# K projected channel-major and scattered by DMA from SBUF to SBUF; attention in pairs of heads, with filler products between the maxima

## The chip, the cores and the metric

The kernel runs on all 8 cores of one Trainium2 chip in one launch. Each core does its share with no exchange between cores. The metric is device microseconds of the slowest core.

## The reference

The input x has shape (2, 1024, 256), float32, with a condition vector of 64 per batch entry. Four layers follow each other:

```
L0: h = x * (cond @ norm_w.T + 1) * rsqrt(mean(x^2) + eps); u = h @ up_w.T; val, gate = split(u)
    h = val * gelu(gate); per-token int8 rounding of h; ternary down_w; x = h @ down_w.T + x
L1: adapter with generated weights Wd + 0.1*dWd(cond), Wu + 0.1*dWu(cond):
    x = x + relu(x @ Wd.T + bd) @ Wu.T + bu
L2: a = gamma * rmsnorm(x) + beta;  q, k, v = a @ W_q.T, a @ W_k.T, a @ W_v.T   (16 heads of 16)
    x = x + alpha * (softmax(q k^T / 4) v) @ W_o.T;  then a swiglu layer with rmsnorm, FF = 1024
L3: layer norm, weight, bias, + tanh(cond @ lin_w.T + lin_b)
```

The change lies in L2's projections and its attention.

## The kernel before

Each batch entry has four cores. A core computes L0 and L1 and the K and V projections for all 1024 tokens of its batch entry, and Q, attention and everything behind it for its own 256 tokens (2 tiles of 128; the host puts them first). Each engine has its queue written out by hand in program order; semaphores join them.

**Float32 by halves.** A product of float32 accuracy is three passes in the float32r format: high times high, low times high, high times low (`passes`). For the scores the passes are stacked in the contraction instead: a head's slot of 64 rows holds Q as high, low, high, zeros and K as high, high, low, and one row of ones in K against the negated row maximum in Q (row `RANK`). So one product of 64 rows gives the score, less the maximum in the second pass. Two heads, a pair, lie in rows 0 to 63 and 64 to 127 of the stacks `QS` and `KS` (8 pairs).

**Token tiles.** From L1 on the tokens go in three sub-blocks `SUBS`: 4, 2 and 2 tiles. The chain for each is `turn_x1`, `adapter_down`, `relu`, `adapter_up`, `x2`, `squares2` and rstd, `normed`, `turn_normed`, `affine`, `input_halves`, `project`. The chain of the last two sub-blocks runs between the projections of the earlier ones.

**Projections.** `project(n)` gives K and V of one token tile in one PSUM bank, tokens on the partitions; unit 1 is Q. ScalarE copies K's high half twice and V once (`projected`), VectorE writes the low half (`projected_low`). `KT` holds them token-major with the 64-element slot of each head; GpSimd fills the ones and zeros. TensorE then turns Q and K: 20 steps `turn` of 4 transposes (4 for Q, 16 for K), each followed by a copy into `QS` or `KS` on ScalarE (one on VectorE). SP starts the last weight loads (W_o, gate and hidden, out) when seven projections are done.

**Maxima.** The softmax maximum of a query row is taken first: TensorE computes 128 rows by 512 scores of one head into one bank (a unit of kind M: 512 keys of one query tile, or 256 keys of both), VectorE reduces it (line 906). There are 64 such units, 8 per pair of heads; units use two banks (later three) in turn. 24 of them stand ahead of the first exponential, among the turns of K. When a pair's maxima are complete, `negate` writes the negated maximum into `QT` and a T unit turns Q again, with a ScalarE copy into `QS`.

**Attention steps.** Four groups of four heads, 16 steps each. A step is one head and 256 keys: at every second step TensorE makes the scores of two heads (four products of 64 rows by 256 columns, line 1342), ScalarE takes one exponential of 128x512 per step (line 659) in four banks in turn, and after four steps `weigh` multiplies with V (16 products into bank 7, line 1231). The remaining 40 M units and the T, O and W units (turn of the output, turn for W_o) are spread over the steps. Each engine walks the same list from `attention_plan`.

Behind it come the W_o projection, the feed-forward, the last norm and the output.

## Time and profile before

| what | value |
|---|---|
| time, median of 3 runs (lowest, highest) | 234.06 us (232.29, 234.53) |
| profiled execution, slowest core (core 3) | span 231.8 us; spans of all cores 222.0 to 231.8 us |
| time of the runs less that span | 2.3 us at the median |
| busy, TensorE products / weight loads | 202.7 us (87%) / 146.0 us (63%) |
| busy, VectorE / ScalarE / GpSimd | 142.6 us (62%) / 107.2 us (46%) / 59.2 us (26%) |
| DMA | 28.42 MB, mostly in the first 95 us and from 131 to 148 us |

The profiled execution's own time is given by its span of first to last instruction; the runs are timed with what lies around it, so they are some 2 us longer. Products are pipelined and their ends modelled, so a busy TensorE need not be at its peak. The profile is that of the slowest core.

### The profile page before, as it was taken

The page shows a single profiled execution, that of the slowest core. Times are in us where ns is not written, and L with a number is a line of the kernel's source. Part 1 is how long each engine was busy: PE and PEld are TensorE (multiplying, and loading weights), DVE is VectorE, ACT ScalarE, POOL GpSimd, SP SyncE. Part 2 cuts the span into 40 slices and gives each one's busy share as a digit, 9 for nine tenths or more (in the row PEclk, how much of TensorE's full clock was granted, in tenths as well). Part 3 has the DMA queues.
Part 4 walks back from the last instruction along what each step waited for, and adds up shares of the span by engine and source line. Part 5 has one row for each costly group of instructions (what it writes and reads, how often), then busy time and mean ns, then how long its engine had stood idle before and what let it go on. Part 6 is the DMA issues. An engine that isn't in the chain of part 4 may idle for free.

```text
span 231.8 us, 3871 instructions; the slowest of 8 cores (222.0 to 231.8 us)
## 1 busy us (share of the span) xinstructions
PE 202.7 (87%) x1529; PEld 146.0 (63%) x1529; DVE 142.6 (62%) x265; ACT 107.2 (46%) x217; POOL 59.2 (26%) x60
## 2 busy tenths in 40 slices
PE   4953799999999996997599989999999997989990
PEld 3931677766665762785488657666565644559990
DVE  2622599276757571999746876778988821046554
ACT  2124622162221420356367656568868798622110
POOL 1002000022001301644250250029999500010003
PEclk9977599999999997999899997999999999999998
DMA  4999999999879996000000089100000000000001
GB/s 93 240 203 277 238 384 273 353 297 301 253 95 338 342 324 234 3 0 0 0 3 0 13 190 322 69 0 0 3 1 3 0 3 0 3 0 0 3 0 45
DMA packets 7937, 28.42 MB, mean 123 GB/s; under 512 B 1008, under 2 KB 2480, under 8 KB 5616
## 3 DMA queue, kind: packets, MB, share of 16 engines
q1 hardware_dynamic: 7920, 28.19, 41.9%
q8 instruction: 12, 0.20, 0.3%
q14 instruction: 5, 0.04, 0.1%
HBM read 27.92 MB, written 0.26 MB: 122 GB/s over the span
## 4 chain that ended last, share of the span: by engine, by line
PE 55%; DMA 16%; DVE 15%; ACT 7%; issue 3%; SPq 2%; POOL 1%; POOLq 0%; DVEq 0%; ACTq 0%
PE PS L1019 11%; DMA ring<-in_genT 9%; DMA RAW<-in_upT 8%; PE PS L980 7%; PE PS L1184 6%; PE PS L1231 6%; PE PS L1386 5%; PE PS L1152 4%; PE PS L1038 4%; DVE NM L906 3%; ACT PT L659 3%; PE PS L1342 3%; PE PS L1060 2%; DVE wuL L694 1%; ACT QTS L566 1%
## 5 line engine op out<-in xcount | busy, mean ns | idle before, releaser
L906 DVE TENSOR_REDUCE NM<-PS 128x1 f32<-128x512 f32 (+1 forms) x64 | 41.4, 685 | 10.7 <-PE PS L1184 10.6
L659 ACT ACTIVATE PT<-PS 128x512 f32<-128x512 f32 x64 | 33.9, 618 | 4.9 <-PE PS L1342 4.7
L1019 PE MATMUL PS<-upH,HH 128*128 128x512 f32 x64 | 23.3, 447 | 7.3 <-ACT upH L551 4.6
L1184 PE MATMUL PS<-KS,QS 64*128 64x256 f32 (+1 forms) x96 | 24.5, 374 | 1.4 <-DVE NM L906 0.9
L559 ACT ACTIVATE HID<-PS,st 128x512 f32<-128x512 f32 x16 | 10.9, 688 | 30.6 <-PE PS L1019 23.9
L383 POOL TENSOR_SCALAR st<-st 128x4 f32<-128x4 f32 (+2 forms) x8 | 1.5, 192 | 87.4 <-ACT junk L475 29.1
L813 DVE SCALAR_TENSOR_TENSOR HID<-PS,st,HID 128x512 f32<-128x512 f32 x16 | 11.9, 747 | 18.0 <-PE PS L1019 18.0
L1019 PE MATMUL PS<-upH,HL 128*128 128x512 f32 x64 | 21.0, 411 | 0.0
L1019 PE MATMUL PS<-upL,HH 128*128 128x512 f32 x64 | 20.9, 409 | 0.0
L1038 PE MATMUL PS<-ring,cond 128*32 128x256 f32 x256 | 17.6, 400 | 3.0 <-DMA ring<-in_genT 3.0
L1184 PEld LDWEIGHTS PS<-KS,QS 64*128 64x128 f32 x96 | 13.6, 192 | 9.8 <-issue 5.8
L1019 PEld LDWEIGHTS PS<-upH,HH 128*128 128x128 f32 x64 | 11.7, 204 | 12.8 <-ACT upH L551 6.1
L1231 PE MATMUL PS<-PT,VS 128*32 128x256 f32 x256 | 17.1, 385 | 1.5 <-ACT OTS L647 1.1
L1342 PE MATMUL PS<-QS,KS 64*128 64x256 f32 x128 | 17.1, 311 | 0.9 <-ACT PT L659 0.9
L1019 PEld LDWEIGHTS PS<-upH,HL 128*128 128x128 f32 x64 | 13.0, 203 | 3.2
L1342 PEld LDWEIGHTS PS<-QS,KS 64*128 64x128 f32 x128 | 11.9, 185 | 4.5 <-ACT PT L659 2.5
L1019 PEld LDWEIGHTS PS<-upL,HH 128*128 128x128 f32 x64 | 12.5, 197 | 3.4 <-DVE upL L723 0.4
L1038 PEld LDWEIGHTS PS<-ring,cond 128*32 128x32 f32 x256 | 7.1, 112 | 10.3 <-DMA ring<-in_genT 4.5
L566 ACT ACTIVATE QTS<-PS 128x1024 bf16<-128x1024 bf16 x8 | 8.2, 1024 | 11.1 <-PE PS L1050 11.1
L1231 PEld LDWEIGHTS PS<-PT,VS 128*32 128x32 f32 x256 | 6.8, 109 | 7.4 <-ACT PT L659 2.8
L542 ACT ACTIVATE KS<-PS 128x512 fp32r<-128x512 f32 x15 | 8.8, 597 | 5.3 <-PE PS L1152 5.1
L723 DVE TENSOR_TENSOR upL<-RAW,upH 128x1024 fp32r<-128x1024 f32 x4 | 4.9, 1224 | 10.2 <-ACT upH L551 10.2
(195 smaller groups left out, 417.8 us busy)
## 6 DMA issues: line engine op xcount, KB each, us to landing
ring<-in_genT SPq DMA_DIRECT2D x16, 1024.0 KB, 10.4
RAW<-in_upT SPq DMA_DIRECT2D x4, 512.0 KB, 12.3
ghRaw<-in_ghT SPq DMA_DIRECT2D x4, 512.0 KB, 10.1
XTR<-in_xT SPq DMA_DIRECT2D x2, 512.0 KB, 15.2
X<-in_x SPq DMA_DIRECT2D x2, 512.0 KB, 20.0
downRaw<-in_downT SPq DMA_DIRECT2D x1, 1024.0 KB, 21.3
ooRaw<-in_outT SPq DMA_DIRECT2D x1, 1024.0 KB, 13.4
qkvRaw<-in_qkvT SPq DMA_DIRECT2D x1, 768.0 KB, 11.0
```

The lines of the kernel that those rows point to most:

```text
L559: nc.scalar.activation(HID[:, t % 2, half * W:(half + 1) * W], PS[:, (2 * u) % 3, :], ACT.Gelu, scale=rs0[:, t:t + 1]).then_inc(gelu_made, 1)
L566: nc.scalar.activation(QTS[:, v % 2, :, :].rearrange("p f n -> p (f n)"), PSB[:, 0:FF], ACT.Copy).then_inc(qt_read, 1)
L659: nc.scalar.activation(PT[:, e % PTS, :], PS[:, EXP_BANKS[e % 4], :], ACT.Exp, scale=0.25).then_inc(exp_made, 1)
L813: nc.vector.scalar_tensor_tensor(h, PS[:, (2 * u + 1) % 3, :], rs0[:, t:t + 1], h, ALU.mult, ALU.mult).then_inc(hid_made, 1)
L906: nc.vector.tensor_reduce(dst, src, AX.X, ALU.max, negate=True).then_inc(s1_read[bank], 1)
L980: mm = nc.tensor.matmul(dst, stationary[a], moving[b_], start=(first and n == 0), stop=(last and n == 2))
L1019: mm = nc.tensor.matmul(PS[:, n % 3, :], (HH, HL)[a][c][:, k, cols], (upH, upL)[b_][:, k, w:w + W], start=(a, b_, k) == (0, 0, 0), stop=(b ...
L1038: mm = nc.tensor.matmul(PS[32 * j:32 * j + 32, 4 + d // PIECES, 0:D], cond2[:, 32 * e:32 * e + 32], ring[:, d % RING, first:first + D], st ...
L1184: mm = nc.tensor.matmul(PS[:, bank, cols], QS[rows, p, P * a:P * a + P], KS[rows, p, keys], start=True, stop=True)
L1231: mm = nc.tensor.matmul(PS[32 * h:32 * h + 32, 7, 0:OWN], VS[:, kt, 4 * g + h, :], PT[:, (4 * J + h) % PTS, OWN * kk:OWN * kk + OWN], star ...
L1342: mm = nc.tensor.matmul(PS[:, EXP_BANKS[(e + j) % 4], OWN * kk:OWN * kk + OWN], KS[rows, p, P * kt:P * kt + P], QS[rows, p, :], start=True ...
L1386: mm = nc.tensor.matmul(PS[:, 5 + f % 3, OWN * vg:OWN * vg + OWN], (ghH, ghL)[a][:, k, ws], (A5H, A5L)[b_][:, k, :], start=(a, b_, k) == ( ...
```

## The change

**K.** `project` now gives K with channels on the partitions: the stationary operand is a 128-column half of the K weights, the moving one the tokens. For sub-block 0 there are two K units (the two halves), for sub-blocks 1 and 2 one each; V has units of two tiles, Q one. The order is K, K, V, Q, V, K, V, K, V. ScalarE copies the high half to `KH`, VectorE writes the low half `KL`. The K weights' columns are reordered while GpSimd splits them, so that the heads of a pair fall into two halves. SP scatters `KH` twice and `KL` once to the rows of `KS` that lie 4 apart: six transfers per sub-block, each of 128 partitions to 16 rows and 8 pairs. The order in a slot is now four rows per dimension: high, low or high, high or low, one. GpSimd fills all of `KS` with ones beforehand (four memsets, each when its ring slot is free), in place of `KT`'s. The 16 turns of K, their copies, and `KT` are gone; the four of Q go one after the other.

**Attention.** A maximum unit now has both heads of a pair, two banks and one reduce over 128x1024 (32 units for 64). 20 of them stand ahead of the exponentials (8 pairs' chunk of 512 keys each, and the rest of the first two pairs), 12 beside. Ahead of the exponentials each one after the first four is followed by three filler products of 512 columns into bank 7, whose result isn't used. A step is a pair of heads and 256 keys: one exponential of 128x1024 over two banks, with two places of two banks in turn; there are 8 steps in a group. A T unit turns two pairs at once, at the last step of the group before. M units have one place of two banks beside the exponentials, the others a second one.

**Waits.** The first maxima wait for the scatter of sub-block 0, the later ones for those of 1 and 2. The weight loads on SP stand behind the scatters and wait for all nine projections. GpSimd's splits of the feed-forward weights no longer wait for the turns of K.

```diff
-Q_UNIT = 1
-PROJ_BANKS = (5, 7, 3, 5, 7, 5, 7, 4, 6)
-TURNS = (("Q", 0, 0, 2, 0, 0), ("K", 0, 0, 1, 1, 1), ("K", 0, 1, 1, 0, 0), ("K", 4, 0, 2, 5, 0),
...
-EXP_BANKS = (4, 5, 6, 3)
+PROJ = (("K", 0, 0, 0), ("K", 0, 1, 1), ("V", 0, 0, 5), ("Q", 0, 0, 7), ("V", 0, 2, 5),
+        ("K", 1, 0, 7), ("V", 1, 4, 5), ("K", 2, 0, 4), ("V", 2, 6, 6))
+TURNS = ((0, 0, 0), (2, 1, 1), (4, 0, 0), (6, 1, 1))
+EXP_BANKS = (3, 5)
+PLACES = (2, 0)
 EARLY = 2
-AHEAD = 2
+AHEAD = 6
...
+    turn = [("T", g, 0, 0) for g in range(GRP)]
+    steps = [[m[2][:1], m[2][1:], [], m[3][:1], [], m[3][1:], [], turn[1:2] + m[4][:1]],
+             [[], m[4][1:] + [("O", 0, 0, 0)], [], m[5][:1], [], m[5][1:], [], turn[2:3] + m[6][:1]],
+             [[], m[6][1:] + [("O", 1, 0, 0)], [], m[7][:1], [], m[7][1:], [], turn[3:]],
+             [[], [("W", 0, 0, 0)], [], [("O", 2, 0, 0)], [], [], [], []]]
+def unit_place(n):
+    if n < BESIDE:
+        return n % 2
+    return int(KINDS[n] == "M")
...
-            sp.wait_ge(proj_mm, 7)
+            def scatter_keys(u):
+                first, n = SUBS[u]
+                tokens = slice(P * first, P * (first + n))
+                made = (2, 4, 5)[u]
+                sp.wait_ge(ks_ones, RING)
+                for part, (src, sem_) in enumerate(((KH, high_made), (KL, low_made))):
+                    sp.wait_ge(sem_, made)
+                    for r in ((0, 1), (2,))[part]:
+                        for j in range(2):
+                            sp.dma_start(KS[SLOT * j + r:SLOT * j + SLOT:4, :, tokens].bitcast(F32),
+                                         src[:, j, tokens].bitcast(F32)).then_inc(k_in[u], 16)
+            for u in range(NS):
+                scatter_keys(u)
+            sp.wait_ge(proj_mm, len(PROJ))
...
+            def key_ones(s):
+                gp.wait_ge(gen_mm, 2 * PIECES - RING + s + 1)
+                nc.gpsimd.memset(KS[:, 2 * s:2 * s + 2, :].bitcast(F32), 1.0).then_inc(ks_ones, 1)
+            for s in range(RING - 1):
+                key_ones(s)
             gp.wait_ge(ld_qkv, 16)
-            halves(qkvH[:, :, :], qkvL[:, :, :], qkvRaw[:, :, :]).then_inc(qkvw_ready, 1)
+            for k in range(KD):
+                hi, lo = (w[:, k, 0:D].rearrange("c (j d p) -> c j d p", j=2, d=DH) for w in (qkvH, qkvL))
+                halves(hi, lo, qkvRaw[:, k, 0:D].rearrange("c (p j d) -> c j d p", j=2, d=DH))
+            halves(qkvH[:, :, D:], qkvL[:, :, D:], qkvRaw[:, :, D:]).then_inc(qkvw_ready, 1)
+            key_ones(RING - 1)
...
-            gp.wait_ge(turn_mm, len(TURNS))
...
             projected(0)
+            projected(1)
             x1_high(3)
-            query_high()
+            projected(2)
+            projected(3)
             affine(1)
             relu(2)
-            projected(2)
-            projected(3)
-            squares2(2)
             projected(4)
             projected(5)
+            squares2(2)
             turned(0)
-            affine(2)
             projected(6)
             turned(2)
+            affine(2)
...
+                for s in range(8):
+                    e = 8 * g + s
+                    act.wait_ge(s2_mm, 2 * e + 2)
+                    if e % 2 == 0 and e >= PTS:
+                        act.wait_ge(pv_mm, e // 2 - 1)
+                    bank = EXP_BANKS[e % 2]
+                    nc.scalar.activation(PT[:, e % PTS, :], PS[:, bank:bank + 2, :].rearrange("p b n -> p (b n)"),
+                                         ACT.Exp, scale=0.25).then_inc(exp_made, 1)
...
             relu_low(2)
             input_halves(1)
-            projected_low(2)
             x2(2)
-            projected_low(3)
-            projected_low(4)
+            projected_low(5)
             normed(2)
-            projected_low(5)
             turned(1)
+            turned(3)
...
+            units(first_units[:1])
             input_halves(2)
-            units(first_units[:2])
-            projected_low(6)
-            units(first_units[2:4])
+            units(first_units[1:2])
             projected_low(7)
...
+            def fill(count, bank):
+                for _ in range(count):
+                    nc.tensor.matmul(PS[:, bank, :], qkvH[:, 1, 0:P], qkvH[:, 0, 0:W], start=True, stop=True)
...
             project(0)
+            project(1)
             turn_x1(3)
-            project(Q_UNIT)
+            project(2)
+            project(3)
             turn_normed(1)
             adapter_down(2)
-            project(2)
-            project(3)
+            project(4)
             adapter_up(2)
-            project(4)
             project(5)
             turn(0)
             turn(1)
-            turn_normed(2)
             project(6)
             turn(2)
-            turned_stacks(1)
+            turn(3)
+            turn_normed(2)
+            turned_stacks(len(TURNS) - 1)
+            pe.wait_ge(k_in[0], 96)
             units(first_units[:2])
             project(7)
...
+            project(8)
+            units(first_units[2:])
+            pe.wait_ge(low_made, 4)
+            for n, u in enumerate(ahead_units + second_units + last_units):
+                if n == len(ahead_units):
+                    pe.wait_ge(k_in[1], 96)
+                if n == len(ahead_units + second_units):
+                    pe.wait_ge(k_in[2], 96)
+                units([u])
+                fill(3, 7)
             units(before)
```

## Rows read from the trace of the kernel before

**Rows 1.** Windows, core 3: length, busy (count) of five engines, clock, DMA share, GB/s.

```profile
116.50:131.80 15.30, 14.72 (x86) 12.32 (x84) 9.98 (x24) 10.32 (x27) 5.39 (x9) 0.98 0.01 2
131.80:155.00 23.20, 22.35 (x117) 14.86 (x116) 16.38 (x29) 14.27 (x28) 3.17 (x3) 0.93 0.51 148
155.00:199.90 44.90, 41.87 (x471) 25.26 (x470) 28.68 (x55) 37.61 (x76) 27.12 (x17) 1.00 0.01 2
199.90:231.80 31.90, 25.76 (x187) 22.91 (x183) 15.90 (x42) 6.04 (x18) 2.66 (x6) 0.97 0.03 9
...
135.00:145.00 10.00, 9.37 (x48) 6.47 (x46) 6.79 (x13) 6.47 (x12) 3.15 (x3) 0.83 0.93 268
```

**Rows 2.** Windows of line 906 alone, the reduces of the maxima: VectorE busy (count).

```profile
131.80:155.00 23.20, 14.91 (x23) 0.93 0.51 148
155.00:199.90 44.90, 26.52 (x42) 1.00 0.01 2
```

**Rows 3.** Groups of instructions by form: busy us, mean ns, idle before, releaser.

```profile
L659 ACT ACTIVATE PT<-PS 128x512 f32<-128x512 f32 x64 | 33.9, 618 | 4.9 <-PE PS L1342 4.7
L906 DVE TENSOR_REDUCE NM<-PS 128x1 f32<-128x512 f32 x32 | 21.1, 686 | 6.1 <-PE PS L1184 6.1
L1152 PE MATMUL PS<-identF,KT 128*128 128x128 f32 x64 | 10.9, 303 | 0.0
L820 DVE TENSOR_REDUCE st<-HID 128x1 f32<-128x1024 f32 x8 | 9.7, 1219 | 0.2
L542 ACT ACTIVATE KS<-PS 128x512 fp32r<-128x512 f32 x15 | 8.8, 597 | 5.3 <-PE PS L1152 5.1
L566 ACT ACTIVATE QTS<-PS 128x1024 bf16<-128x1024 bf16 x8 | 8.2, 1024 | 11.1 <-PE PS L1050 11.1
```

**Rows 4.** Timeline, merged runs of one instruction: start, length of the whole run.

```profile
156.91 1.88 DVE L906 TENSOR_REDUCE NM<-PS 128x2 f32<-128x512 f32 x3
194.79 4.03 ACT L659 ACTIVATE PT<-PS 128x512 f32<-128x512 f32 x8 [0.58 <-PE PS L1342]
```

**Rows 5.** The chain that ended last, 116 to 134 us: start, length.

```profile
118.86 1.45 PE PS L980 x12
...
120.33 1.09 ACT QT L533 x2
121.42 0.92 ACT A L510 x2
...
125.15 0.70 DVE X L771
...
128.00 1.34 DVE XN L779 x2
...
130.05 1.39 PE PS L980 x6
...
131.87 0.43 PE PS L1184 x2
```

**Rows 6.** Timeline around GpSimd's split of the qkv weights and its memset of VS.

```profile
89.92 1.93 PE L1038 MATMUL PS<-ring,cond 128*32 128x256 f32 x16 [2.05 <-DMA ring<-in_genT]
93.32 3.52 POOL L393 TENSOR_TENSOR qkvL<-qkvRaw,qkvH 128x1536 fp32r<-128x1536 f32 x1
93.42 3.70 DVE L694 TENSOR_TENSOR wuL<-wu,wuH 128x256 fp32r<-128x256 f32 x1
97.04 0.68 DVE L762 TENSOR_TENSOR RL<-R,RH 128x512 fp32r<-128x512 f32 x1
102.64 2.34 POOL L422 MEMSET VS<- 128x2048 f32 x1
```

**Rows 7.** Timeline of the SP queue, four weight loads issued.

```profile
131.84 3.06 SPq L359 DMA_DIRECT2D ghRaw<-in_ghT  x4
```

**Rows 8.** TensorE's timeline in the last group of attention steps, without maxima.

```profile
190.33 1.07 PE L1231 MATMUL PS<-PT,VS 128*32 128x256 f32 x16
191.33 0.85 PE L1342 MATMUL PS<-QS,KS 64*128 64x256 f32 x8
192.89 1.07 PE L1231 MATMUL PS<-PT,VS 128*32 128x256 f32 x16 [0.70 <-ACT OTS L647]
194.92 1.07 PE L1231 MATMUL PS<-PT,VS 128*32 128x256 f32 x16
```

More of the change, by code:

```diff
@@ L1134, in project @@
                 mm.then_inc(proj_mm, 1)
             def turn(n):
-                kind, first, p, pairs, bank, _ = TURNS[n]
-                if n == 0:
-                    pe.wait_ge(hid_made, 2 * NT)
-                    pe.wait_ge(low_made, Q_UNIT + 1)
-                if kind == "K":
-                    pe.wait_ge(low_made, {0: 5, 4: 7, 6: 9}[first])
-                earlier = [m for m in range(n) if TURNS[m][4] == bank]
+                p, bank, _ = TURNS[n]
+                pe.wait_ge(low_made, 3)
@@ L1144, in turn @@
+                earlier = [m for m in range(n) if TURNS[m][1] == bank]
                 if earlier:
-                    engine = TURNS[earlier[-1]][5]
+                    engine = TURNS[earlier[-1]][2]
                     pe.wait_ge(turn_read[engine], turn_reads(engine, earlier[-1]))
-                for a in range(pairs):
-                    for i in range(4 // pairs):
+                for a in range(2):
+                    for i in range(OT):
                         heads = slice(2 * (p + a), 2 * (p + a) + 2)
-                        src = QT[:, i, heads, :] if kind == "Q" else KT[:, (first + i) , heads, :]
-                        col = (W // pairs) * a + P * i
+                        col = OWN * a + P * i
@@ L1320, in _ @@
+            for n, u in enumerate(ahead_units + second_units + last_units):
[5 more added lines that the diff above has]
+                fill(3, 7)
             units(before)
-            for n in range(14, 20):
-                turn(n)
-                units(ahead_units[n - 12:n - 11])
-            turned_stacks(16)
+            pe.wait_ge(low_made, 5)
@@ L1325, in _ @@
+            pe.wait_ge(v_made, 4)
             for g in range(GRP):
[L1326 to L1349 removed]
@@ L1367, in _ @@
             pe.wait_ge(xb5_made, 1)
-            for n in range(unit[0] - 3, unit[0]):
-                pe.wait_ge(s1_read[unit_bank(n)], bank_uses(n))
+            pe.wait_ge(s1_read[0], place_uses(unit[0] - 1))
             for i in range(OT):
```

361 lines of the change are left out of this document (157 added, 204 removed), and 4 rows, old and new, of the table TURNS.

## The prediction

> **What bounds the kernel now.** I read the windows table first, at four boundaries taken from the chain that ended last: the projections, the maxima ahead of the exponentials, the attention steps, the tail [rows 1]. TensorE is busy 14.72 of 15.3 us, 22.35 of 23.2 and 41.87 of 44.9, at a granted clock of 0.93 or more on average (0.83 from 135 to 145 us). VectorE has 16.38 of 23.2 us and 28.68 of 44.9, ScalarE 37.61 of 44.9. So TensorE sets the pace in the two middle stretches, with ScalarE near it in the second, and VectorE has room. Then I looked at what VectorE's time is: 64 maxima over 128x512, 23 of them in the first stretch and 42 in the second (one lies across), 41.44 us [rows 2]. So about two thirds of the maxima now lie beside exponentials. The forms give the lengths of single instructions [rows 3]; the timeline gives what they cost back to back: 8 exponentials in 4.03 us, 0.49 each, and 3 maxima in 1.88 us, 0.60 each [rows 4]. Last the chain from 116 to 134 us: it goes through products and then the chain of the last token tiles (query copy, affine, relu, halves, X, squares, XN, turn, project), with almost no waiting [rows 5].
>
> The sum goes by the profiled execution: span 231.8 us, which is 2.3 us under the median of 234.06; I take these 2.3 us as unchanged.
>
> **Ahead of 116 us.** GpSimd no longer fills the free rows of KT (0.21+0.93 us twice); it writes ones over all of KS, four memsets of 128x2048, each 2.34 us by the VS row [rows 6]. Three wait for ring slots of the 13th to 15th piece; the third can end about 91, ahead of qkvRaw's arrival at 91.78. They may hold up quantising on VectorE near 82 us; TensorE waits there for the ring until 89.92 anyway [rows 6], so nothing. The fourth comes behind the qkv split and ends near 99.5; sub_rstd(0), queued behind it, waits for squares until 101.39. The split itself becomes six operations for two. Per element they cost the same: K 2 x (0.3+0.65), the rest 1.04+2.38, end at 97.2 for 96.84. This matters since wuL, a two-input VectorE operation on SBUF, lasted 3.70 us and ended just behind GpSimd's 3.52 us one, and RL follows on the chain [rows 6]. The smaller pieces let wuL through sooner, but RL needs R until 95.4 and is then held by the last piece. Take +0.3; ends -1.5 (RL slips in) and +2 (reordered reads are slow on GpSimd; no row shows one).
>
> The Trainium skill (GPSIMD Engine Reference, section 7, Performance pitfalls for Q7 kernels) has reads of SBUF at steps over 8 bytes cost about half as much again per element. K's part is now read at steps of 128 bytes; an estimate by that page is 0.8 us more, and by it the sum would be 0.5 us above mine. No row here decides it.
>
> **Projections, 116.5 us to the first maximum (131.8 before).** The product volume stays: project(0) to (6) and one x12 or x6 block each, 1.39 to 1.50 us [rows 5]. What changes is the order. Both K halves of sub 0 come ahead of turn_x1(3), and V and Q ahead of turn_normed(1). I walk it in the new order:
> - TensorE: project(0), (1) to 119.7, turn_x1(3) to 120.1, V to 121.5, Q to 122.9, turn_normed(1) 123.4, adapter_down(2) 124.1.
> - ScalarE: KH copy to 120.5, T1H 121.1, V 122.3, the two query copies (1.09) 124.1, affine(1) 125.2, relu(2) 125.7 (122.7 before).
> - VectorE: RH and RL to 126.5, four halves (1.42) to 128.0, X 128.7 (125.85 before). TensorE waits for RL from 125.5 and for the halves, so project(5) runs 128.05 to 129.45.
> - ScalarE: projected(5) 130.1, squares2(2) 131.3 (they were issued ahead of these copies before); GpSimd's rstd 0.99, to 132.4; VectorE's two XN, 0.7 to 1.4 beside GpSimd's l3mul and l3add, to 133.9; turned(1) 134.5.
> - TensorE: turn(3) needs bank 1, which turned(1) frees, and turn_normed(2) is queued behind it: to 135.6. VectorE's turned(3) ends at 135.9, first maximum 136.0.
> That is +4.2 us. Ends +2 (XN and the copies overlap better) and +5. SP issues the six scatters of sub 0 from 120.5 to 125.1, at 0.77 us each like ghRaw [rows 7]; 6 x 256 KB at the 268 GB/s at which the weights came from 135 to 145 us [rows 1] are 5.9 us, so I have them land near 130, ahead of 136. Weights move behind proj_mm 9 and scatter 2, to about 143 to 156, and GpSimd's splits no longer wait for turns; they are due at 207: nothing.
>
> **Maxima ahead of the exponentials (23.2 us before).** Of 64 single maxima 40 now stand ahead of the first exponential instead of 24, as 20 double ones. The 64 turns of K (10.9 us of modelled busy time) leave TensorE, and 15 ScalarE copies of 0.60 behind them [rows 3]. A double maximum is not in the trace; the bounds are two single ones back to back, 1.20, and 1024 elements as L820 has them, 1.22 alone [rows 3], or 1.13 at the interval (0.60 plus 512 elements at 0.533, from 1219-686 ns). TensorE needs about 0.43 (half of 8 products in 0.85, [rows 8]) plus three fills of 0.23 (a sixth of an x6 block), 1.1, so VectorE paces it. I take 1.17. Unit 0 to 137.8, input_halves(2) 139.2, unit 1, then project(7), its copy and projected_low(7) to 142.2, project(8) ahead of unit 2, which starts at 142.65; 18 units end at 163.7. Negation, four transposes, the QS copy (0.6) and the products' latency: 1.4, first product for an exponential at 165.1. So 29.1 us for 23.2, +5.9; ends +4.5 (1.13, no gap at project(8)) and +7.5.
>
> **Attention steps (44.9 us before).** 64 exponentials of 0.49 become 32 of about 0.92 (0.49 plus 0.43, the difference of the 1024 and 512 element copies), 1.04 alone. Maxima here: 24 single ones' worth for 40. Per two steps TensorE has 4+4 products, 16 of P times V (1.07) and mostly one double unit. The old end of the stretch, without maxima, shows the pace of such a pair of steps: from one weighing to the next 2.56 us with an extra unit, 2.03 without [rows 8]. Walking the loop of two places gives nearly the same: products 0.43 and 0.22 until ScalarE starts, exponential 1.04, 0.1 until TensorE sees it, and the second exponential 0.92 behind the first: 2.05 without a unit; with one TensorE's own 0.43+0.43+1.0+0.43 decides, 2.3. At the group ends the turned Q of the next group is only now issued, behind the last weighing, and its ScalarE copy (0.6) stands behind the last exponential: 3.2 for the pair of steps, three times; the output copy behind the exponential holds O back: 3.4, twice. The groups are then 2.7+2.3+2.3+3.2 = 10.5 (the first two steps wait for the one place that maxima have left), twice 3.4+2.3+2.3+3.2 = 11.2, and 2.4+2.3+2.05+2.05 = 8.8 without maxima; with 1.8 until the last weighing is done the sum is 43.5. The other end is ScalarE alone, 32 x 0.92 and 2.5 at the two ends: 31.9. The old rows are nearest to the walk, but it puts a full wait on each step; I take 42.5, -2.4 us. The tail from 199.9 is untouched.
>
> **Sum.** 0.3+4.2+5.9-2.4 = +8.0: span 239.8, time **242.1 us**.
>
> **Rivals.**
> - ScalarE paces the attention steps alone, everything else hidden: row halves of a pair (rows 0 to 63, 64 to 127) overlap on TensorE, for which 8 products in 0.85 us [rows 8] speak. Then -13.0 instead of -2.4: 231.5 us, **faster**. It decides if the stretch from first exponential product to residual is under 32.6 us. Against it are the group ends, where the order of the queues puts turn, copy and product in series. 0.07.
> - The mild end of each term: 0+2+4.5-5.5 = +1: 235 us, within 1%. 0.12.
> - The scatter is late: 16 destination rows per transfer, no row shows such a one. At a quarter of the rate it lands at 142, six us behind 136, and every maximum is queued behind it: 248 us. It decides if k_in[0] comes later than 136. 0.13.
> - The fills don't hold the clock: at 1.2 GHz a unit and its fills need about 2.0 us and TensorE paces the ahead stretch, +15 us. Against it: it was 0.93 with the engine busy 96% [rows 1], and that share stays about the same; at 0.83 a unit needs 1.3, which is +2.5 and inside the range. 0.03.
> - The forecast, 238 to 246: 0.65.
>
> **Range and chances.** Outside go the fast rival, half of the mild one and the worst of the late scatter: 236 to 248.5. A measurement of this kernel tells about 1% from no change. Faster by over 1%: 0.07; within: 0.12; slower: 0.81.
>
> **What would show it.** First double maximum near 136 (131.8), first exponential product near 165 (155.0), residual near 207.6 (199.9). VectorE busy nearly throughout from 142 to 164 with reduces of about 1.2 us and TensorE's clock at 1.0; exponentials at 1.04 us; ScalarE waiting about a microsecond at three group ends. PE idle for RL and AL near 126 and for bank 1 near 133. Wrong if the first maximum waits for a DMA, if double maxima take under 1.1 us, or if pairs of steps go at 2 us throughout.

## The result, and the profile after

The changed kernel takes 245.49 us (median of 4 runs, 245.01 to 245.88) against 234.3 us (4 runs, 232.29 to 234.72): a ratio of 1.051, interval 1.046 to 1.057. It is slower, as forecast (242.1, range 236 to 248.5), by 3.4 us more than the forecast had it. The profiled execution took 245.81 us, its slowest core, core 0, 243.9 us for the 231.8 us of core 3 before.

The windows table of core 0, cut at the same four places as [rows 1] (columns as there):

```profile
115.73:136.67 20.94, 17.14 (x114) 15.39 (x113) 10.14 (x19) 9.29 (x20) 4.41 (x7) 0.91 0.46 114
136.67:168.72 32.05, 27.11 (x126) 15.39 (x125) 26.30 (x27) 4.60 (x8) 17.17 (x12) 0.97 0.43 131
168.72:211.95 43.23, 38.27 (x453) 22.45 (x453) 17.44 (x25) 34.79 (x40) 13.03 (x9) 0.92 0.01 2
211.95:243.90 31.95, 25.79 (x187) 22.94 (x183) 15.90 (x42) 6.02 (x18) 2.66 (x6) 0.95 0.03 9
```

Against [rows 1] the second stretch is where the time went: 32.05 for 23.2 us. In it VectorE is busy 26.30 us, but TensorE, whose clock is 0.97, is busy 27.11. The reduces of the maxima alone, which answer to [rows 2]:

```profile
136.67:168.72 32.05, 24.19 (x20) 0.97 0.43 131
168.72:211.95 43.23, 14.70 (x12) 0.92 0.01 2
```

The groups by form, for [rows 3]. Double exponentials take 31.0 us for 33.9, double maxima 38.9 us in all for some 41.4; so ScalarE and VectorE have less to do than before, and the time is longer all the same:

```profile
L683 ACT ACTIVATE PT<-PS 128x1024 f32<-128x1024 f32 x32 | 31.0, 1024 | 8.3 <-PE PS L1357 8.1
...
L927 DVE TENSOR_REDUCE NM<-PS 128x4 f32<-128x1024 f32 x16 | 19.6, 1224 | 16.9 <-PE PS L1210 16.6
L927 DVE TENSOR_REDUCE NM<-PS 128x2 f32<-128x1024 f32 x16 | 19.3, 1223 | 2.5 <-PE PS L1210 1.5
...
L1178 PE MATMUL PS<-qkvH 128*128 128x512 f32 x48 | 15.6, 433 | 0.0
```

One core's stretch can be off by a microsecond or two with its clock: core 3 before was granted 0.66 of it from 140 to 145 us, and took 23.2 us ahead of the exponentials where six of its seven neighbours took 22.3. So from here on I use stage lengths by core: from VectorE's cast of wuH to the first product of project(0) ("head"), to the first maximum's product ("lead"), to the first product of an exponential ("ahead"), to the residual ("attention"), to the end ("tail"). Some executions of these kernels show four cores together at a lower clock: the times are medians of all executions, the ratios compare only those without it (so they are not the quotients of the medians), and where most had it, the time stands without a ratio and the stages decide. The medians over eight cores, in us; each column its own median, from one profiled execution of each kernel:

```
kernel                             head  lead  ahead  attn.  tail   span
before                             24.6  15.7  22.3   44.8   32.0   228.8
after                              23.6  20.3  33.2   41.8   32.0   239.6
after, no fillers                  24.4  20.3  31.5   43.2   32.0   241.0
after, two fillers                 23.2  19.6  31.0   43.3   32.0   240.7
after, fillers of 384 columns      24.4  19.6  31.0   43.3   31.9   238.7
after, the lead in the old order   24.0  19.0  33.2   42.8   32.0   241.5
after, K's parts in 16 rows each   23.7  19.6  33.5   42.3   32.0   241.4
after, maxima in steps in a row    23.9  20.1  33.3   42.0   31.9
after, maxima every second step    23.6  19.6  34.4   36.2   32.0   236.7
after, two pairs fewer ahead       24.4  19.6  28.0   47.0   31.9   239.1
after, the weights split in two    24.7  19.6  33.2   42.5   32.0   242.2
before, exponentials in pairs      24.5  16.0  22.6   45.6   32.0   231.4
reordered, fillers of 384          24.1  16.2  28.8   36.3   31.9   226.1
reordered, fillers of 512          24.1  15.9  31.6   37.0   32.0   229.0
```

The first two rows are the result: -1.0, +4.6, +10.9, -3.0 and 0, together +11.5, for a time that grew by 11.2. The head is the least certain of them: within one execution it differs by 2 us and more from core to core (22.3 to 24.6 us in the changed kernel).

### The profile page after: what moved, and what is told of

The parts are those of the page before. It is cut to its first block, busy times and chain, and to the rows that moved or that the text cites. A ratio compares the mean times of both kernels' runs of the same rounds, so it can differ in the third digit from the quotient of the medians.

```text
span 243.9 us, 3818 instructions; the slowest of 8 cores (235.1 to 243.9 us)
## 1 busy us (share of the span) xinstructions
PE 207.6 (85%) x1549; PEld 148.2 (61%) x1549; DVE 141.8 (58%) x230; ACT 93.8 (38%) x156; POOL 66.7 (27%) x64
## 3 DMA queue, kind: packets, MB, share of 16 engines
q1 hardware_dynamic: 10512, 31.33, 43.3%
## 4 chain that ended last, share of the span: by engine, by line
PE 53%; DMA 16%; DVE 13%; ACT 10%; issue 3%; SPq 3%; POOL 1%; POOLq 0%; DVEq 0%; ACTq 0%
PE PS L1035 10%; PE PS L996 9%; DMA smallSB<-in_smallW 8%; DMA ring<-in_genT 7%; PE PS L1178 5%; PE PS L1398 5%; ACT PT L683 5%; PE PS L1210 5%; DVE NM L927 4%; PE PS L1054 3%; PE PS L1262 3%; PE PS L1357 3%; PE PS L1076 2%; SPq L354 2%; DVE XN L804 2%
## 5 line engine op out<-in xcount | busy, mean ns | idle before, releaser
L927 DVE TENSOR_REDUCE NM<-PS 128x2 f32<-128x1024 f32 (+1 forms) x32 | 38.9, 1223 | 19.5 <-PE PS L1210 18.1
L683 ACT ACTIVATE PT<-PS 128x1024 f32<-128x1024 f32 x32 | 31.0, 1024 | 8.3 <-PE PS L1357 8.1
L1210 PE MATMUL PS<-KS,QS 64*128 64x256 f32 (+1 forms) x96 | 16.8, 409 | 2.1 <-DVE NM L927 2.1
L1262 PE MATMUL PS<-PT,VS 128*32 128x256 f32 x256 | 18.0, 401 | 0.5 <-ACT PT L683 0.5
L1210 PEld LDWEIGHTS PS<-KS,QS 64*128 64x128 f32 x96 | 8.5, 204 | 12.9 <-issue 10.8
L1357 PE MATMUL PS<-QS,KS 64*128 64x256 f32 x128 | 14.0, 322 | 2.5 <-ACT QS L667 2.0
L1178 PE MATMUL PS<-qkvH 128*128 128x512 f32 x48 | 15.6, 433 | 0.0
L1357 PEld LDWEIGHTS PS<-QS,KS 64*128 64x128 f32 x128 | 10.2, 207 | 5.6 <-ACT PT L683 2.1
L667 ACT ACTIVATE QS<-PS 128x512 fp32r<-128x512 f32 x4 | 2.4, 597 | 22.6 <-PE PS L1221 22.5
L845 DVE TENSOR_SCALAR HID<-HID,st 128x1024 f32<-128x1024 f32 x8 | 10.6, 1320 | 0.3
## 6 DMA issues: line engine op xcount, KB each, us to landing
XTR<-in_xT SPq DMA_DIRECT2D x2, 512.0 KB, 15.9
```

The lines of the kernel that those rows point to most:

```text
L683: nc.scalar.activation(PT[:, e % PTS, :], PS[:, bank:bank + 2, :].rearrange("p b n -> p (b n)"), ACT.Exp, scale=0.25).then_inc(exp_made, 1)
L927: nc.vector.tensor_reduce(dst, src, AX.X, ALU.max, negate=True).then_inc(s1_read[place], 1)
L1178: nc.tensor.matmul(PS[:, bank, :], qkvH[:, 1, 0:P], qkvH[:, 0, 0:W], start=True, stop=True)
L1210: mm = nc.tensor.matmul(PS[:, bank + j, cols], QS[rows, p, P * a:P * a + P], KS[rows, p, keys], start=True, stop=True)
L1262: mm = nc.tensor.matmul(PS[32 * h:32 * h + 32, 7, 0:OWN], VS[:, kt, 4 * g + h, :], PT[:, (2 * J + h // 2) % PTS, W * (h % 2) + OWN * kk:W ...
L1357: mm = nc.tensor.matmul(PS[:, EXP_BANKS[e % 2] + j, OWN * kk:OWN * kk + OWN], KS[rows, p, P * kt:P * kt + P], QS[rows, p, :], start=True, ...
```

## The experiments

**What paces the maxima ahead of the exponentials.** Three kernels change only the fillers behind each unit. Without them:

```
-                fill(3, 7)
```

> The changed kernel without the three filler products behind each maximum. Theory: the fills make TensorE the pace of the ahead stretch. In the trace of the changed kernel a unit and its fills take 1.34 us (0.43 of products and 0.91 to the next unit: 3 x 0.23 and about 0.2 until the next weights are in), against 1.19 us from reduce to reduce when VectorE is never waiting. Without them 16 units save 0.15 us each, 2 to 3 us in the stretch from first maximum to first exponential product (33.2 us at the median core), if the clock holds; 243 us. Rival: the fills hold the clock, as they are named for; without them the granted clock in the stretch falls to the 1.2 GHz level, but since VectorE paces and the two products of 0.43 then take 0.86 us, still under 1.19, the stretch gains just as much and only the first attention steps lose 1 to 2 us. Second rival: VectorE itself needs 1.34 us per double maximum; then nothing changes.

Two for three:

```
-                fill(3, 7)
+                fill(2, 7)
```

> The changed kernel with two filler products behind each maximum instead of three. Measured so far: with three, units come 1.34 us apart and 17 reduces take 21.89 us; with none, 17 take 19.32 us, but the granted clock falls to the 1.2 GHz level from 148 to about 168 us and the attention stretch grows by 1.4 us. Theory: TensorE paces with three; with two a unit costs it 0.43+0.46+0.2 = 1.1, under VectorE's 1.13, so the ahead stretch falls from 33.2 to about 30 us, the clock holds, and the attention stretch stays at 41.8. Rival: two fills are too few to hold the clock; then it looks like the run without fills (31.5 and 43.2).

And three of 384 columns:

```
-  matmul(PS[:, bank, :],     qkvH[:, 1, 0:P], qkvH[:, 0, 0:W], ...)
+  matmul(PS[:, bank, 0:384], qkvH[:, 1, 0:P], qkvH[:, 0, 0:384], ...)
```

> The changed kernel with one edit: each of the three filler products behind a unit has 384 columns instead of 512. The intervals of 1.34 us between double maxima with fillers and 1.13 us without them are from the earlier profiles. Theory 1 (TensorE paces the ahead units, because a filler costs 0.23 us and the group some 0.2 us more): a filler falls to about 0.17 us, the interval to about 1.15 to 1.18 us, and 17 units give back 3 us: the stretch ahead of the exponentials goes from 33.2 to about 30.2 us at the median core, with VectorE waiting little. Rival 2 (the interval is the fillers' fixed cost per instruction, not their columns): the interval stays over 1.3 us and the stretch at 33. Rival 3 (less filler means a lower granted clock): the pace is 1.15 on some cores, but a core whose granted clock falls to 0.5 takes 40 us or more, as two cores did with two fillers of 512 columns.

First the changed kernel. Its TensorE timeline (core 0) from the second gap on, and then VectorE's:

```profile
146.44 0.50 PE L1210 MATMUL PS<-KS,QS 64*128 64x512 f32 x2
146.87 0.98 PE L1178 MATMUL PS<-qkvH 128*128 128x512 f32 x3
147.78 0.50 PE L1210 MATMUL PS<-KS,QS 64*128 64x512 f32 x2
148.21 0.98 PE L1178 MATMUL PS<-qkvH 128*128 128x512 f32 x3
```

```profile
143.73 21.90 DVE L927 TENSOR_REDUCE NM<-PS 128x2 f32<-128x1024 f32 x17 [0.57 <-PE PS L1210]
```

Unit follows unit every 1.34 us: 0.43 for the two products and 0.91 for three fillers, and TensorE never rests. I had 0.43 + 3 x 0.23 = 1.12. The middle filler takes 0.24 us to the next start, the first 0.34 and the last 0.33: some 0.2 us of each interval lies where the fillers and the unit's products meet. VectorE needs less: without fillers, with two, and with three narrow ones the same 17 reduces take (core 4 each):

```profile
144.46 19.32 DVE L927 TENSOR_REDUCE NM<-PS 128x2 f32<-128x1024 f32 x17 [1.64 <-PE PS L1210]
```

```profile
143.16 19.32 DVE L927 TENSOR_REDUCE NM<-PS 128x2 f32<-128x1024 f32 x17 [1.18 <-PE PS L1210]
```

```profile
139.81 19.32 DVE L927 TENSOR_REDUCE NM<-PS 128x2 f32<-128x1024 f32 x17 [1.20 <-PE PS L1210]
```

That is 1.14 us each, VectorE's own pace, and so by all three kernels the three fillers of 512 columns are the pace in the changed one. But none of the three is faster. No fillers: 246.57 us, ratio 1.047 (1.033 to 1.060). Two: 253.22 us, ratio 1.072 (1.061 to 1.083). Three narrow ones: 257.82 us (248.41 to 258.89) beside 233.8. The reason is the granted clock (TensorE's busy time and count, clock, DMA share, GB/s), core 1 of the kernel with two fillers:

```profile
140.00:145.00 5.00, 3.79 (x16) 0.84 0.79 208
145.00:150.00 5.00, 5.00 (x12) 0.50 0.97 259
150.00:155.00 5.00, 5.00 (x12) 0.50 0.94 288
155.00:160.00 5.00, 5.00 (x12) 0.50 0.21 86
160.00:165.00 5.00, 5.00 (x14) 0.50 0.00 0
165.00:170.00 5.00, 5.00 (x16) 0.50 0.00 0
170.00:175.00 5.00, 3.73 (x20) 0.50 0.00 0
```

The clock is at its lower level, 1.2 GHz, and stays there to 180 us, although TensorE is busy throughout up to 170. That core takes 41.1 us ahead of the exponentials; core 7 of the same kernel takes 42.2, and core 0 of the one with 384 columns 42.6, while their neighbours take 29 to 31. Why one core falls and its neighbour does not stays open: from 140 to 145 us core 4 of the same kernel was busy for the same 3.79 us at a clock of 0.81, and had 1.00 from 145 to 165. Without any fillers every core's clock falls, and costs little: core 3 is granted 0.56 from 145 to 150 us and 0.50 to 165, but its units, two products each, are short, and the 19.32 us are kept. Of theory and rivals of the last run both came out: the pace was TensorE's, and the fillers' columns decide whether the clock holds on all cores. The chip is as slow as its slowest core, so the median core's gain, 31.0 for 33.2, is not the kernel's; and in all three kernels the median core gives 1.4 or 1.5 us of it back in the attention steps (43.2 or 43.3 for 41.8), which begin at a lower clock (0.58 from 165 to 170 us on core 4 of the kernel with two fillers).

**The order of the lead.**

```
-  project(0) project(1) turn_x1(3) project(2) project(3)[Q] turn_normed(1) adapter_down(2) ...
+  project(0) turn_x1(3) project(1) turn_normed(1) adapter_down(2) project(2) project(3) ... project(4)[Q]
```

(ScalarE's and VectorE's programs follow; Q's bank is 5 for 7.)

> The changed kernel with the order of the lead put back to that of before as far as the new units allow: the turn of the last tiles ahead of the second K half, V and Q behind the adapter's steps, squares ahead of the Q and K copies. Theory: the order, not the scatter, made the lead (first projection product to first maximum) 20.3 us at the median core for 15.7 before; walked as in the prediction it gives 16 to 17, so 4 us less, 241.5 us. Rival: the scatter's landing holds the first maximum; then the lead stays over 19 us, and the first maximum waits for a DMA.

247.14 us, ratio 1.046 (1.031 to 1.061): the lead shrinks by 1.3 us of 4.6. RL and AL no longer hold TensorE, but Q comes later, and now its low half does; the two waits of TensorE that are left, 2.8 us (core 4, where the kernel before waits 0.6):

```profile
126.89 1.09 PE L1171 MATMUL PS<-identF,QT 128*128 128x128 f32 x8 [1.96 <-DVE QT L817]
...
131.56 0.73 PE L1210 MATMUL PS<-KS,QS 64*128 64x512 f32 x4 [0.83 <-ACT QS L572]
```

What feeds this wait costs more than before. The forms in the changed kernel: two ScalarE copies into QT whose four parts are interleaved, and VectorE's low half:

```profile
L565 ACT ACTIVATE QT<-PS 128x512 fp32r<-128x512 f32 x2 | 2.1, 1142 | 0.8 <-PE PS L996 0.8
...
L817 DVE TENSOR_TENSOR QT<-PS,QT 128x512 fp32r<-128x512 f32 x1 | 1.1, 1066 | 3.5 <-ACT QT L565 3.5
```

The copies took 1.09 us before, both together [rows 5].

**Four rows apart, or sixteen in a row.** K's scatter and Q's copies as blocks of 16 rows for each part:

```
-  KS[SLOT * j + r:SLOT * j + SLOT:4, :, tokens]
+  KS[SLOT * j + DH * r:SLOT * j + DH * r + DH, :, tokens]
```

> The changed kernel with the scatter going to 16 rows one after the other (rows 16r to 16r+15 of a slot, ones at row 48) instead of rows 4 apart, and Q laid out to match, as it was in the kernel before. In the changed kernel the two Q copies on ScalarE take 2.07 us for 1.09 before, and VectorE's low half 1.07 for 0.69. Theory: the interleaved writes of Q cost this and lie on the lead; with blocks of 16 the copies are back at 1.09 and 0.69 and the lead falls from 20.3 to about 19 us. The scatter may take longer to land (3.9 us now for 256 KB); with about 6 us between the last landing and the first maximum it has to take twice as long to show. Rival: the scatter to 16 neighbouring rows is so slow that the first maximum waits for it, lead over 21 us.

247.6 us, ratio 1.049 (1.038 to 1.060). ScalarE's two copies go back to 1.1 us and VectorE's low half to 0.7. TensorE's wait for RL, which stands behind these copies in ScalarE's order, falls from 1.49 to 0.66 us (core 4 each). But the lead is 19.6, which other variants have with no edit there: the gain is taken by the scatter. The last column is the median time from issue to landing, for the changed kernel and then for this one (core 4):

```profile
KS<-KH SPq DMA_DIRECT2D x8, 128.0 KB, 2.5
KS<-KL SPq DMA_DIRECT2D x2, 256.0 KB, 5.3
```

```profile
KS<-KH SPq DMA_DIRECT2D x8, 128.0 KB, 5.9
KS<-KL SPq DMA_DIRECT2D x2, 256.0 KB, 11.5
```

The same bytes take over twice the time to land when the 16 rows are neighbours (the two other groups go from 3.9 to 6.8 us and from 2.8 to 7.2; all these times hold the wait behind earlier transfers). The first maximum then waits for them:

```profile
135.27 0.73 PE L1210 MATMUL PS<-KS,QS 64*128 64x512 f32 x4 [1.11 <-DMA KS<-KL]
```

In the changed kernel no product waits for a transfer; the six of the first sub were issued from 120.43 to 124.85 and had landed near 130, 6 us ahead of use. The Trainium skill (SBUF — State Buffer, "Door 1: The DMA port swizzle") has the port of a partition follow from its bits 2 to 4 and 6. By it 16 neighbouring partitions reach 4 ports and 16 partitions 4 apart within a half reach 8; the ratio of about 2 between the landings (5.9 to 2.5, 11.5 to 5.3) agrees; the other two groups have 1.7 and 2.6.

**Where the maxima stand among the exponentials.** In the changed kernel the units stand in odd steps, right behind a weighing (the products with V); only the first two, in steps 0 and 1 of the first group, are in a row. The first variant has more units in consecutive steps, the turns of Q a step earlier and O, the turn of the output, at step 3:

```
-  [[m[2][:1], m[2][1:], [], m[3][:1], [], m[3][1:], [], turn[1:2] + m[4][:1]],
+  [[m[2][:1], m[2][1:], m[3][:1], [], m[3][1:], [], turn[1:2], m[4][:1]],
```

> The changed kernel with another order of the attention steps: the turned Q of the next group one step earlier (step 6 for 7), the maxima that it needs one step earlier, the output turn two steps later (step 3 for 1). Theory (the walk of the prediction): the group ends cost 0.9 us each, three times, and the output copy 1.1 us, twice, since turn, copy and product stand in series there; with the new order the stretch from first exponential product to residual falls from 41.8 us at the median core to 37 to 39, the time to about 242. Rival: TensorE paces the steps by its own work, the ends are hidden; under 1 us. Everything ahead unchanged.

Then units in the even steps, which have no weighing, and never two in a row, one more unit ahead; turns and O as in the first variant:

```
+  [[m[2], [], m[3][:1], [], m[3][1:], [], turn[1:2] + m[4][:1], []],
```

> The changed kernel with maxima beside the exponentials in every second step only (never two in a row), the turned Q one step earlier and the output turn at step 3; for that one more unit stands ahead. Theory: of the 41.8 us, TensorE's waits for the copy of the turned Q (0.7 and twice 0.25), for the output copy (0.76, twice) and for the place (1.08) are in series and go away: attention 38.5 to 39.5 us, ahead +1.3 to +1.9 for the extra unit. Rival: as with the first reordering, another wait takes their place (42.0 there); then attention stays over 41.

And one in which four units fewer are ahead; their steps beside the exponentials follow, and turns and O as in the first variant:

```
-AHEAD = 6
+AHEAD = 4
```

> The changed kernel with four units fewer ahead of the exponentials (first chunks of pairs 6 and 7), these four beside them, the turned Q one step earlier and the output turn at step 3. Theory: a unit ahead costs 1.34 us in full, one beside costs TensorE's 0.43 if its place is free; the ahead stretch falls by 5.4 to 27.9. Beside, maxima now stand in consecutive steps, and as the run with the turn a step earlier showed, TensorE then waits about 1.1 us for the one place of maxima, about eight times: attention 46 to 50 us instead of 41.8. So about the same time as the changed kernel, 243 to 247. Rival: the waits hide behind the exponentials; then 41.8 to 43.5, and 240 us.

What ScalarE's exponentials waited for in the attention steps (us in total, times, longest), after, in consecutive steps, in every second step (core 0 each):

```profile
ACT PT L683 <- PE PS L1357: 8.1, 10, 1.5
```

```profile
ACT PT L683 <- PE PS L1357: 8.0, 11, 1.6
...
PE PS L1210 <- DVE NM L927: 4.2, 4, 1.1
```

```profile
ACT PT L684 <- PE PS L1358: 2.1, 6, 0.7
```

TensorE's own idle time names what was in its way. Five of its waits on core 4, three in the changed kernel, then one of four alike in consecutive steps, then the longer of the two in every second step:

```profile
164.02 0.50 PE L1210 MATMUL PS<-KS,QS 64*128 64x256 f32 x4 [1.08 <-DVE NM L927]
...
174.66 0.41 PE L1230 MATMUL PS<-identF,OTS 128*128 128x128 f32 x2 [0.76 <-ACT OTS L673]
...
193.19 0.74 PE L1357 MATMUL PS<-QS,KS 64*128 64x256 f32 x8 [0.69 <-ACT QS L667]
```

```profile
181.75 0.50 PE L1210 MATMUL PS<-KS,QS 64*128 64x256 f32 x4 [1.11 <-DVE NM L927]
```

```profile
165.63 0.50 PE L1358 MATMUL PS<-QS,KS 64*128 64x256 f32 x4 [0.64 <-ACT PT L684]
```

In the changed kernel the waits between the first product of an exponential and the residual add up to 5.3 us: 1.5 for the output copy OTS (0.76 twice), 1.2 for the copy of the turned Q (0.69 and twice 0.25), 0.5 for the negated maxima ahead of it, 1.1 for the one place of maxima (once, at the two units in a row) and 1.0 for exponentials. In consecutive steps they are 4.9: the waits at the group ends are gone, but a unit right behind another finds the place still held by VectorE, four times for 4.4 us. These cores also lose some time to a lower clock (0.66 from 170 to 175 us), so the stage is 42.0, and nothing is gained (244.42 to 250.38 us in five executions). In every second step the place is free in time as well, and 1.1 us of waits are left. These 4.2 us, and one unit fewer beside, are most of the 5.0 us by which the stage falls on core 4 (41.2 to 36.2; median 41.8 to 36.2). One unit more ahead costs 1.2 us there. The time is 241.83 us, ratio 1.024 (1.009 to 1.040). No run separates the three edits in it (turn and O moved, a free step between units, units away from the weighing); the first, with units in a row, gained nothing.

Four units fewer ahead (245.37 us, ratio 1.043, interval 1.032 to 1.054) only moves time: -5.2 ahead, +5.2 in attention.

**Exponentials in pairs alone**, put into the kernel before:

```
-  activation(PT[:, e % PTS, :], PS[:, EXP_BANKS[e % 4], :], ACT.Exp)
+  activation(PT[:, e % PTS:e % PTS + 2, :], PS[:, EXP_BANKS[e % 4]:EXP_BANKS[e % 4] + 2, :], ACT.Exp)  # even e
```

> The kernel before with one exponential of 128x1024 for two of 128x512 (two banks 3 and 4, or 5 and 6), nothing else. This is one part of the change alone. ScalarE saves about 2 x 0.49 - 0.92 = 0.06 us each, 32 times, but the two places of two banks couple it more tightly to TensorE. Theory: TensorE paces the steps (41.87 of 44.9 us busy), so the stretch stays within 1 us of 44.9 and the time within 1% of before. Rival: ScalarE paces it; then 2 to 3 us less, 231 to 232. Second rival: the coarser places stall TensorE, 2 us and more slower.

237.44 us beside 237.05. Attention goes from 44.8 to 45.6. ScalarE is busy 31.4 us for 33.9, and waits 7.7 for 4.7 (core 3 each). So the larger exponentials alone are no gain in these steps; that the wait grows because one exponential now needs the scores of two steps is my reading of it, not shown.

**The split of the projection weights** in two operations again (K's rows then stand in another order than Q's, so the scores are other numbers, at the same work):

```
-  for k in range(KD): halves(hi, lo, qkvRaw[:, k, 0:D].rearrange(...))
-  halves(qkvH[:, :, D:], qkvL[:, :, D:], qkvRaw[:, :, D:])
+  halves(qkvH[:, :, :], qkvL[:, :, :], qkvRaw[:, :, :])
```

> The changed kernel with GpSimd's split of the projection weights in two operations again, as in the kernel before, so that K's columns keep their old order; K's rows then stand in another order than Q's and the scores are other numbers, at the same work. In the changed kernel the split took 7.0 us for 5.1 and ended near 98.4, and from the weights' split for the adapter to the first projection it is 23.6 us at the median core (24.6 before). Theory 1 (the pieces let the two-input VectorE operation on the adapter's weights through sooner, and this is the 1.0 us): with two operations the stretch is 24.6 again and the whole 1 us longer. Rival 2 (the 1.0 us comes from what the change takes off GpSimd and the queues there, the two KT memsets and their waits): it stays at 23.6. Rival 3 (the strided pieces cost on the path): it is under 23, down to 22.

247.48 us, ratio 1.057 (1.040 to 1.074). The head is 24.7 us, as in the kernel before (24.6), and longer than in all kernels with pieces (23.2 to 24.4). Over all cores of the eleven profiles with pieces the median is 24.0, over those of the three without it is 24.6: about 0.5 us, half of what the first two rows of the table suggest. Two VectorE operations, each with two inputs in SBUF, show where it can come from; after (core 4), then here (core 4):

```profile
86.85 0.91 DVE L719 TENSOR_TENSOR wuL<-wu,wuH 128x256 fp32r<-128x256 f32 x1
88.92 0.75 DVE L787 TENSOR_TENSOR RL<-R,RH 128x512 fp32r<-128x512 f32 x1 [1.16 <-ACT R L531]
```

```profile
88.26 0.43 DVE L716 TENSOR_TENSOR wuL<-wu,wuH 128x256 fp32r<-128x256 f32 x1
90.33 3.98 DVE L784 TENSOR_TENSOR RL<-R,RH 128x512 fp32r<-128x512 f32 x1 [1.64 <-ACT R L528]
```

Before, wuL took 3.70 us on core 3, beside GpSimd's long subtraction [rows 6]; on the other seven cores RL did, 3.5 to 3.8 us. So it is here: RL takes 2.7 to 4.0 us on seven cores, and wuL 3.70 on core 3. In pieces neither takes over 1.3 us on any core of the changed kernel, although the split as a whole takes longer, 7.0 us for 5.1:

```profile
91.43 0.66 POOL L428 CAST qkvH<-qkvRaw 128x256 fp32r<-128x256 f32 x1 [0.20 <-DMA qkvRaw<-in_qkvT]
92.16 0.95 POOL L429 TENSOR_TENSOR qkvL<-qkvRaw,qkvH 128x256 fp32r<-128x256 f32 x1
93.06 0.66 POOL L428 CAST qkvH<-qkvRaw 128x256 fp32r<-128x256 f32 x1
93.80 1.21 POOL L429 TENSOR_TENSOR qkvL<-qkvRaw,qkvH 128x256 fp32r<-128x256 f32 x1
```

**The findings together.** The old order of the lead, maxima in every second step with one more unit ahead, and further edits of order: the last token tiles' halves ahead of the first units, project(6) ahead of the turns, and the third and fourth turn of Q behind these two units, where TensorE had idled 2.2 us for AL.

```
 DVE:  ... projected_low(5) turned(1) +input_halves(2) units[:2] turned(3) projected_low(7) ...
 PE:   ... project(5) project(6) turn(0) turn(1) turn_normed(2) units[:2] +turn(2) +turn(3) project(7) project(8) ...
       (lead in the old order; maxima every second step; banks 4, 5 for 5, 4 of project(6), (7))
```

> A version out of the findings: the lead's order of the kernel before, the third and fourth turn of Q behind the first two units, the halves of the last token tiles ahead of these units, the first V product of the second token group ahead of the turns, maxima in every second step of the attention, one more unit ahead, fillers of 384 columns. From the stages measured so far: lead 19.0 or less (18.5), ahead 34.4 less 3.3 for 18 intervals at 1.15 and less about 3 for the gap at the two late projections, so 28; attention 36.2; head 23.6. Against the kernel before (15.7, 22.3, 44.8 and 24.6) that is +2.8 +5.7 -8.6 -1.0 = -1.1 us, so 0.99 to 1.00 of it. If the parts do not add (the gap is TensorE's own work, or the clock falls), it stays near the version with every second step alone, 1.02 of the kernel before.

> The version out of the findings, with fillers of 512 columns again instead of 384; nothing else is edited. With 384 columns seven of eight cores took 28.8 us ahead of the exponentials, and one, whose granted clock went to 0.50 from 137 to 176 us, took 41.4. Theory 1 (the width of the fillers decides whether a core's clock holds, and TensorE paces the units): the interval is 1.34 us again, the stretch 28.8 plus 18 x 0.19 = 32.2 us on every core, none at 0.50 for more than 10 us; median span 229.5 and the slowest core 233 to 235, time 235 to 237, within 1% of the kernel before. Rival (the lower clock comes from the denser program around the units, whatever the fillers): one or more cores still take over 40 us and the time is 243 or more. Rival (the pace was not the fillers'): under 30 us on all cores and a time of 230, faster than before.

With fillers of 384 columns: 244.15 us (233.97 to 252.88). Seven of eight cores take 28.8 us ahead, two show a span of 223; core 0 takes 41.4, its clock at 0.50 from 140 us to beyond 170. There a unit comes every 1.98 us, as these two reduces of core 0 show:

```profile
147.53 1.22 DVE L928 TENSOR_REDUCE NM<-PS 128x2 f32<-128x1024 f32 x1 [0.76 <-PE PS L1210]
149.51 1.22 DVE L928 TENSOR_REDUCE NM<-PS 128x2 f32<-128x1024 f32 x1 [0.76 <-PE PS L1210]
```

With 512 columns no core does: 234.03 us (13 runs, 233.29 to 235.66) beside 233.83 (17 runs), ratio 1.005 (1.001 to 1.009). The windows of its slowest core, 3:

```profile
117.00:132.00 15.00, 14.07 (x107) 13.03 (x104) 8.56 (x18) 9.05 (x21) 4.50 (x7) 1.00 0.49 125
132.00:163.60 31.60, 28.63 (x139) 16.88 (x140) 28.02 (x29) 5.37 (x10) 17.98 (x12) 1.00 0.49 150
163.60:199.90 36.30, 34.95 (x449) 20.55 (x449) 16.41 (x24) 34.16 (x40) 12.27 (x9) 1.00 0.01 2
```

Against [rows 1]: 15.0 for 15.3, 31.6 for 23.2, 36.3 for 44.9. The 11 us are won back by changes of order alone, and no more: what attention gains (8.6 us) the stretch ahead takes. It did not beat the kernel before; no version here did.

## Why the prediction came out as it did

The direction and the rank of the terms held; the size was 3.4 us short, and one step of it failed.

- **Ahead of 116 us** (+0.3 forecast): -1.0 at the median core, of which about 0.5 stands over all profiles. The end that I named for a gain, RL slips in, is what happened, and the run with two operations again gives it back. I had read the wait off core 3, where wuL was held; on the seven other cores it was RL, so there may have been more to gain there than I saw. K's pieces took 3.48 us for the 1.9 that I worked out, so the split ended near 98.4 for 97.2; nothing was late for it. The Trainium skill's half as much again for reads at long steps (GPSIMD Engine Reference, section 7, Performance pitfalls for Q7 kernels) points the right way and is short here: 0.66 us for 0.3, 0.95 and 1.21 for 0.65, so 1.6 us more for the pieces; half of 1.9 would have been 0.95, not the 0.8 that I wrote.
- **Lead** (+4.2): +4.6 at the median, and on core 0 the waits are where the walk put them. TensorE waits for RL from 125.60 to 127.09 and 0.35 for AL, XN comes at 132.63 and takes 1.43, the first maximum starts at 136.67 for 136.0. The near match of this end is in part luck: core 0 began at 115.73 for the 116.5 of the walk, so its lead is 20.94 us for the 19.5 walked, and the eight transposes behind the last wait took 1.9 us at a clock of 0.50. The lead's old order gives back only 1.3 of the 4.6. The last version, with two turns behind the first units and project(6) ahead of the turns, has a lead of 15.9, so the rest too was order, in part work moved behind the first maximum. QT's copies (2.1 us for 1.09) were costed at the price of the old layout; they stand ahead of affine and relu on ScalarE, and so the microsecond came into the wait for RL, as the run with 16 rows in a row showed (0.66 us for 1.49).
- **Maxima ahead** (+5.9): +8.8 on core 0 against core 3 before, +10.9 at the median. **This is the step that failed: "TensorE needs about 0.43 ... plus three fills of 0.23 ..., 1.1, so VectorE paces it."** TensorE needs 1.34 and paces it; VectorE would have kept 1.14, near the 1.13 that I had from the interval. Eighteen units took 23.8 us (143.16 to 166.97) for the 21.05 forecast: 2.75 of the 2.95 us by which core 0 missed. The other 2 us at the median: on both core 0 and core 4 TensorE idles 2.21 us for AL, but on core 4 the clock is 0.50 when project(7) starts, and unit three comes 8.0 us after the first where core 0 needs 6.5; and core 3 before, my base, was 0.9 us above its neighbours.
- **Attention** (-2.4): -3.0 at the median, -1.7 for core 0 against core 3. The walk's 43.5 beside core 0's 43.2 is luck: that core had a clock of 0.50 from 170 to 175 us, and four of its neighbours took 41.2. But the walk's pieces hold: the second group went 3.3, 2.3, 1.9 and 3.2 us on core 4 for the 3.4, 2.3, 2.3 and 3.2 walked, and the waits at the group ends are there. They are part of what holds the stage: 3.2 of the 5.3 us of TensorE's idle time, as against 1.1 for the place. Consecutive steps removed them and put waits for the place in their stead; every second step removed both, and reached 36.2 us. With that it showed how far the rival "ScalarE paces" (31.9) reaches: not at this order, but 5.6 us of the way to it with another, at 1.2 us more ahead.
- **Tail** (0): 0.
- **Rivals.** The late scatter (248 us) did not occur at rows 4 apart; at neighbouring rows landing took 11.5 us and the first maximum waited 1.1. It was a matter of which rows, which I had not looked at. The clock rival (at 1.2 GHz about 2.0 us a unit) occurs as worked out, 1.98, once fillers are fewer or narrower. That rival had 0.03 for the kernel as it is, and there it did not occur: the fillers of 512 columns are both what holds the clock and what paces the stretch.

## What to carry over

Filler work has two prices: its own time in the interval, the seams between fillers and unit included, and the clock that is lost on some cores when it is cut; read the interval off a timeline of TensorE before an engine is called the pace, and judge an edit of it by the slowest of all cores. Where a copy stands between two products of one engine, put what feeds it a step earlier, and where an engine hands over a single place, leave it a step between uses: one without the other gained nothing here, both together 5.6 us in the attention steps for 1.2 us ahead of them. The larger exponentials alone gained nothing. A change that moves work into another stretch is paid at the pace of the engine that bounds that stretch, and here the fillers had made TensorE that engine.

## What the hardware showed beside that

- A scatter into 16 neighbouring partitions lands in 5.9 us (128 KB) and 11.5 us (256 KB), into 16 partitions 4 apart in 2.5 and 5.3, each with its wait behind earlier transfers.
- Copies from PSUM into an SBUF tile at steps of four elements: 2.1 us for two of 128x512 on ScalarE for 1.09, and 1.07 for 0.69 on VectorE. The Trainium skill (SBUF — State Buffer, "Door 1: The DMA port swizzle") has lines of 16 bytes in SBUF, with a penalty for each access that goes to a new line; a step of four floats is such a one each time, and these rows, which are writes, agree. The same note counts a step of up to four floats as free; at exactly four the rows show a cost.
- The same GpSimd cast costs 0.66 us for 128x256 at reordered reads and 1.03 for 128x1024 in order (core 0).
- Two VectorE operations with two SBUF inputs took 0.4 to 1.3 us beside GpSimd operations of 0.6 to 1.2 us (changed kernel, all cores). Beside a subtraction of 3.5 us the one that met it took 2.7 to 4.0 (kernel before and kernel with the split in two).
- A core whose clock had gone to 0.50 stayed there for over 30 us, though TensorE was busy throughout for the first 25 of them (core 1 with two fillers, from 145 us; core 0 of the reordered kernel with 384 columns, from 140 us).
